# A graph layer on eight cores: the last two tiles loaded in pieces of 896 KB, with three loads in flight

### What is the reference?

```python
def reference(x, adj, W, b):          # x 8192 x 256, adj 8192 x 8192, W 256 x 256
    h = jnp.maximum(_layernorm(x, axis=-1), 0.0)
    A = (adj != 0).astype(x.dtype)
    deg = jnp.sum(A, axis=0)
    return x + A @ (h @ W + b) / deg[:, None]
```

### What does the change do?

The seventh tile comes in 4 loads of 896 KB, the eighth in three of 896 KB and then pieces of 512, 512, 384, 256 and 128 columns (256, 256, 192, 128 and 64 KB). The first four of these loads wait for the load 5, 4, 4 and 3 places ahead of them to land; the next wait for the load 3 places ahead. When the first load of the eighth tile has landed, all five short pieces are issued at once. VectorE makes the flags of the first five pieces of the eighth tile and counts the last three itself; ScalarE's sums write into the space of `h_full`, since they are now 1792 columns wide.

```diff
--- before.py
+++ after.py
@@ -47,7 +47,7 @@
 
 DEG_CHUNK = OTHERS // 4
 
-DEG_PARTS = [[DEG_CHUNK] * 4] * (TILES - 2) + [[DEG_CHUNK // 2] * 8] + [[DEG_CHUNK // 2] * 6 + [768, 640, 384]]
+DEG_PARTS = [[DEG_CHUNK] * 4] * (TILES - 1) + [[DEG_CHUNK] * 3 + [512, 512, 384, 256, 128]]
 assert all(sum(parts) == OTHERS for parts in DEG_PARTS)
 SUMS = 1 + max(len(parts) for parts in DEG_PARTS)
 COL_GAP = 9 * R
@@ -55,8 +55,10 @@
 RING_PIECES = len(DEG_PARTS[TILES - 2])
 LAST_PARTS = DEG_PARTS[TILES - 1]
 LAST_FIRST = [sum(LAST_PARTS[:k]) for k in range(len(LAST_PARTS))]
-LAST_SUMMED = len(LAST_PARTS) - 2
-WINDOW = 5
+LAST_SUMMED = len(LAST_PARTS) - 3
+RING_WINDOWS = (5, 4, 4, 3)
+WINDOW = 3
+assert len(RING_WINDOWS) == RING_PIECES
 
 ROW_PITCH = P * ROW_GROUPS * R + 9 * R
 X_PITCH = P * BATCH * F + 5 * R
@@ -133,7 +135,8 @@
         last_flags = mask[:, 0:OTHERS // R, :].rearrange("p g r -> p (g r)")
         ring_flags = mask[:, OTHERS // R:2 * OTHERS // R, :].rearrange("p g r -> p (g r)")
         flags = sb("flags", [P, 2, DEG_CHUNK], U8)
-        own_flags = sb("own_flags", [P, 2, R], BF16)
+        own_flags = sb("own_flags", [P, R], BF16)
+        summed_flags = h_full[:, :, :, :].rearrange("p a g f -> p a (g f)").bitcast(BF16)
         w_sb = sb("w_sb", [P, FH, F], FP32)
         b_pad = sb("b_pad", [P, F], FP32)
         ones = sb("ones", [P, P], FP16)
@@ -244,11 +247,9 @@
 
                     sp.wait_ge(s_adj_used, n - SLOTS + 1)
                 piece = n - (len(adj_order) - RING_PIECES)
-                if 0 <= piece < WINDOW:
-
-                    sp.wait_ge(*adj_loaded(n - piece - 3 + piece // 2))
-                elif piece >= WINDOW:
-                    sp.wait_ge(*adj_loaded(n - WINDOW))
+                if piece >= 0:
+
+                    sp.wait_ge(*adj_loaded(n - RING_WINDOWS[piece]))
                 if load[0] == "row":
                     sp.dma_start(adj_ring[:, n % SLOTS, 0:ROW_GROUPS * R], rows_from(load[1])).then_inc(s_adj[n % SLOTS], 16)
                 else:
@@ -261,8 +262,8 @@
             for k, (first, length) in enumerate(zip(LAST_FIRST, LAST_PARTS)):
                 if k < WINDOW:
                     sp.wait_ge(*adj_loaded(n - WINDOW + k))
-                else:
-                    sp.wait_ge(s_last[k - WINDOW], 16)
+                elif k == WINDOW:
+                    sp.wait_ge(s_last[0], 16)
                 sp.dma_start(last_in[:, first:first + length], cols_from(TILES - 1, k)).then_inc(s_last[k], 16)
 
             stores = ((0, TILES - 2), (TILES - 2, TILES - 1), (TILES - 1, TILES))
@@ -317,7 +318,7 @@
                 act.wait_ge(*mask_made(t // ROW_GROUPS))
                 if t == 0:
                     act.wait_ge(s_deg_zeroed, 1)
-                nc.scalar.activation(own_flags[:, 0, :], mask[:, t, :].bitcast(FP8), ACT.Copy,
+                nc.scalar.activation(own_flags[:, :], mask[:, t, :].bitcast(FP8), ACT.Copy,
                                      accum_out=deg_parts[:, t, 0:1]).then_inc(s_own, 1)
 
             act.dma_start(w_sb[:, :, :], w.rearrange("p (h f) -> p h f", h=FH)).then_inc(s_w, 16)
@@ -348,7 +349,7 @@
                     act.wait_ge(s_own, TILES)
                 if k >= 2:
                     act.wait_ge(s_summed, k - 1)
-                nc.scalar.activation(own_flags[:, k % 2, 0:DEG_PARTS[t][part]], flags_at.bitcast(FP8), ACT.Copy,
+                nc.scalar.activation(summed_flags[:, k % 2, 0:DEG_PARTS[t][part]], flags_at.bitcast(FP8), ACT.Copy,
                                      accum_out=deg_parts[:, t, 1 + part:2 + part]).then_inc(s_summed, 1)
 
             for part in range(RING_PIECES):
@@ -499,37 +500,38 @@
             add_degrees(0, last - 1)
             make_ring_flags(ring_pieces[1])
             invert_degrees(0, last - 1)
-            for t in range(last - 1):
-                make_ring_flags(ring_pieces[2 + t])
+            for t in (0, 1):
+                finish(t)
+            make_ring_flags(ring_pieces[2])
+            for t in (2, 3):
+                finish(t)
+            make_ring_flags(ring_pieces[3])
+            for t in (4, 5):
                 finish(t)
             make_last_flags(0)
+            add_degrees(last - 1, last)
             make_last_flags(1)
-            add_degrees(last - 1, last)
-            make_last_flags(2)
             invert_degrees(last - 1, last)
-            make_last_flags(3)
             finish(last - 1)
-            for k in range(4, LAST_SUMMED):
+            for k in range(2, LAST_SUMMED):
                 make_last_flags(k)
 
-            k = LAST_SUMMED
-            first, length = LAST_FIRST[k], LAST_PARTS[k]
-            dve.wait_ge(s_last[k], 16)
-            dve.wait_ge(s_deg, deg_steps[0])
+            def count_last(k, flags_at, start, out):
+
+                first, length = LAST_FIRST[k], LAST_PARTS[k]
+                dve.wait_ge(s_last[k], 16)
+                dve.wait_ge(s_deg, deg_steps[0])
+                deg_step(nc.vector.tensor_scalar(flags[:, flags_at, 0:length], last_in[:, first:first + length], 0.0,
+                                                 start, ALU.not_equal, ALU.add, accum_out=out))
+
             dve.wait_ge(s_adj_used, adj_index["deg", last - 2, 3] + 1)
-            deg_step(nc.vector.tensor_scalar(flags[:, 0, 0:length], last_in[:, first:first + length], 0.0, None,
-                                             ALU.not_equal, ALU.add, accum_out=deg_parts[:, last, 1 + k:2 + k]))
+            for k in range(LAST_SUMMED, len(LAST_PARTS) - 1):
+                count_last(k, (k - LAST_SUMMED) % 2, None, deg_parts[:, last, 1 + k:2 + k])
             dve.wait_ge(s_summed, RING_PIECES + LAST_SUMMED)
             dve.wait_ge(s_deg, deg_steps[0])
             deg_step(nc.vector.tensor_reduce(last_sum[:, :], deg_parts[:, last:TILES, :], AX.X, ALU.add))
-
-            k = LAST_SUMMED + 1
-            first, length = LAST_FIRST[k], LAST_PARTS[k]
-            dve.wait_ge(s_last[k], 16)
-            dve.wait_ge(s_deg, deg_steps[0])
-            deg_step(nc.vector.tensor_scalar(flags[:, 1, 0:length], last_in[:, first:first + length], 0.0,
-                                             last_sum[:, 0:1], ALU.not_equal, ALU.add,
-                                             accum_out=deg[:, last:TILES]))
+            k = len(LAST_PARTS) - 1
+            count_last(k, (k - LAST_SUMMED) % 2, last_sum[:, 0:1], deg[:, last:TILES])
             invert_degrees(last, TILES)
             finish(last)
```

### What does the profiler show before the change?

The page is one execution under the profiler, slowest core; times in us unless marked ns, Lnnn a source line. Parts: engine busy times, 40 slices in busy tenths (PEclk is TensorE's granted clock), DMA queues, the critical chain, the costliest instruction groups (busy, mean ns, idle before and its releaser), DMA issues.

```text
span 224.4 us, 2563 instructions; the slowest of 8 cores (221.5 to 224.4 us)
## 1 busy us (share of the span) xinstructions
PE 152.6 (68%) x688; PEld 71.5 (32%) x688; DVE 157.8 (70%) x337; ACT 81.3 (36%) x149; POOL 36.5 (16%) x23
## 2 busy tenths in 40 slices
PE   0049999999999998997999799898769200000000
PEld 0013444444444443443444344343358100000000
DVE  0587887876868785687687878745777786797554
ACT  0366527436353470532415145050230000037780
POOL 1031230330430303123043030223000000000000
PEclk9999999999999999999999999999999955555555
DMA  6999999999999999999999999999999999899994
GB/s 192 280 313 353 336 336 360 335 333 345 334 344 348 324 332 318 336 342 329 348 343 345 342 328 358 336 340 340 342 328 330 337 351 337 269 299 320 332 344 112
DMA packets 14047, 72.77 MB, mean 324 GB/s; under 512 B 1489, under 2 KB 2642, under 8 KB 9938
## 3 DMA queue, kind: packets, MB, share of 16 engines
q1 hardware_dynamic: 13888, 72.36, 96.5%
q10 hardware_dynamic: 146, 0.26, 0.3%
HBM read 71.57 MB, written 1.05 MB: 324 GB/s over the span
## 4 chain that ended last, share of the span: by engine, by line
DMA 82%; DVE 6%; issue 5%; ACT 4%; SPq 2%; DVEq 0%; ACTq 0%
DMA adj_ring<-rows 45%; DMA adj_ring<-cols 31%; DMA h_parts<-cols 6%; ACT h_full L302 4%; DVE flags L425 2%; SPq L253 1%; SPq L240 1%; DVE mask L411 1%; DVE veps L388 1%; DVE shift L404 0%; DVE rstd L401 0%; DVE newt L399 0%; DVE newt L396 0%; DVE flags L530 0%; DVE x_own L453 0%
## 5 line engine op out<-in xcount | busy, mean ns | idle before, releaser
L561 PE MATMUL ps_z<-mask,h_parts 128*128 128x512 fp8e5 x512 | 117.3, 383 | 2.0 <-POOL h_parts L283 1.9
L561 PEld LDWEIGHTS ps_z<-mask,h_parts 128*128 128x128 f16 x512 | 50.2, 99 | 64.8 <-issue 6.3
L411 DVE TENSOR_SCALAR mask<-adj_ring 128x2048 uint8<-128x2048 f32 x32 | 45.3, 1416 | 23.3 <-DMA adj_ring<-rows 23.2
L425 DVE TENSOR_SCALAR_CACHE_REDUCE flags<-adj_ring 128x1792 uint8<-128x1792 f32 x24 | 48.5, 2020 | 16.2 <-DMA adj_ring<-cols 15.9
L283 POOL TENSOR_TENSOR h_parts<-h_full,h_parts 128x1024 f16<-128x1024 f32 x16 | 35.8, 2236 | 115.9 <-ACT h_parts L313 115.9
L550 PE MATMUL ps_count<-mask,ones 128*128 128x512 fp8e5 x128 | 33.7, 386 | 17.4 <-DVE mask L411 17.4
L302 ACT ACTIVATE h_full<-x_ring,shift,rstd 128x256 f32<-128x256 f32 x56 | 29.1, 589 | 25.4 <-DVE shift L404 25.4
L351 ACT ACTIVATE own_flags<-mask 128x896 bf16<-128x896 fp8e5 (+1 forms) x15 | 14.1, 939 | 39.5 <-DVE mask L465 37.2
L550 PEld LDWEIGHTS ps_count<-mask,ones 128*128 128x128 f16 x128 | 12.2, 98 | 33.7 <-issue 20.2
L292 ACT ACTIVATE root<-rvar 128x4 f32<-128x4 f32 x16 | 3.3, 205 | 47.7 <-DVE rvar L390 47.7
L378 DVE BATCH_NORM_STATS2 stats<-x_ring 128x6 f32<-128x256 f32 x56 | 19.6, 414 | 0.1
(11 more groups left out here) (32 smaller groups left out, 48.8 us busy)
## 6 DMA issues: line engine op xcount, KB each, us to landing
adj_ring<-rows SPq DMA_DIRECT2D x32, 1024.0 KB, 20.9
adj_ring<-cols SPq DMA_DIRECT2D x24, 896.0 KB, 18.8
x_ring<-x SPq DMA_DIRECT2D x14, 512.0 KB, 17.7
adj_ring<-cols SPq DMA_DIRECT2D x8, 448.0 KB, 6.9
h_parts<-cols SPq DMA_DIRECT2D x6, 448.0 KB, 6.8
x_own<-x SPq DMA_DIRECT2D x2, 512.0 KB, 5.5
out<-x_own SPq DMA_DIRECT2D x1, 768.0 KB, 7.4
h_parts<-cols SPq DMA_DIRECT2D x1, 384.0 KB, 6.1
```

Source lines behind the costliest of these rows:

```text
L411: nc.vector.tensor_scalar(mask[:, g:g + ROW_GROUPS, :].rearrange("p g r -> p (g r)"), adj_ring[:, n % SLOTS, 0:ROW_GROUPS * R], 0.0, float ...
L425: nc.vector.tensor_scalar(flags[:, i % 2, 0:length], adj_ring[:, n % SLOTS, 0:length], 0.0, None, ALU.not_equal, ALU.add, accum_out=deg_pa ...
L561: last = nc.tensor.matmul(ps_z[fh][ih][:, :], h_part[:, h_slot(g), fh * P:(fh + 1) * P], moving(g, ih), start=(g == 0 and h_part is h_hi), ...
```

### What were the times without the change?

| | |
|---|---|
| time, median of 3 runs | 225.78 us (225.26 to 225.92) |
| the profiled execution: its own time | 225.96 us |
| its span on the slowest core (core 6) | 224.4 us (all cores 221.5 to 224.4) |
| busy: PE, DVE, ACT | 68%, 70%, 36% of the span |
| chain that ended last: DMA, DVE, ACT | 82%, 6%, 4% |
| DMA over the span | 72.77 MB, mean 324 GB/s |
| L425, count of 1792 columns on VectorE | 24 times, 2.02 us each |
| L465 and L472, flags of 896 columns on VectorE | 15 times, about 0.62 us each |
| L411, flags of 2048 columns on VectorE | 32 times, 1.42 us each |
| L351, sum of 896 columns on ScalarE | 0.94 us each |
| L320, sum of 1024 columns on ScalarE | 8 times, 1.04 us each |
| 896 KB loads of `cols`, issue to landing | 18.8 us (median of 24) |
| 448 KB loads of `cols`, issue to landing | 6.9 us (median of 8) |

### What was predicted before the run?

Behind the last matmul the core only streams, so the last landing and the work behind it set the end. Terms -0.7 (dip), -0.4 (lower rate), +0.3 (tail) gave -0.8 us: 225.0 us, range 223.6 to 226.6.

### What happened to the run time?

The edit hardly moved the run time (+0.43%).

The kernel after takes 227.23 us (median; 226.55 to 227.96), the kernel before, run beside it, 226.06 us (225.22 to 227.06). The ratio is 1.0043, with a 95% interval of 1.0027 to 1.0058: about 1.0 us slower, where 0.8 us faster was forecast.

The account below looks back on a forecast made before the run.

Parts of the forecast that it names:

- new entry: Seventh tile's load waits stepping down 5, 4, 4, 3: keeps 2.7 MB in flight, gets back about 0.7 us.
- the stream: Loads behind the last matmul: about 0.7 us back from steadier loading, perhaps 0.4 us from a higher rate.
- The tail: Work behind the last landings: last count 0.3 us shorter, ScalarE probably ends last and loses 0.6 us; net 0.3 lost.
- unfavourable case: Stream gains nothing, ScalarE's 4 us follow a load landing 2.4 us before the end: 227.1 us; slower by over 0.3%: 0.21.
- the dip: Where seven 896 KB loads give way to small ones: engines at 0.60, 228 GB/s for 2 us, costing 0.7 us.
- its other side: Lower rate is shared HBM's, lost stream time is made up, late ScalarE work costs: 227.1 us; over 0.3% slower: 0.21.

Follow-up runs that it names:

- new last tile alone: Against the kernel before: seventh tile kept in eight 448 KB loads with old waits, only the eighth tile as in the change; 231.45 us, ratio 1.0048.
- abrupt entry: Against the kernel after: the seventh tile's loads wait 3, 3, 3, 3 places ahead instead of 5, 4, 4, 3; 230.86 us, ratio 1.0030 to before.

### Why was the prediction wrong?

**The main cause.** The kernel got 1.0 us slower, where 0.8 us faster was forecast, because its last large piece is 896 KB. Its last packet comes only 2.41 us before the last packet of all, and behind it stand 1.09 us of flags on VectorE, then 1.70 us and two times 0.61 us of sums on ScalarE. The final sum of the degrees waits for all of them: it starts 2.43 us behind the last packet read, where it was 1.08 us. With the new last tile alone the kernel took 1.0048 of the time before; with the old last tile behind the new entry it took 0.9996. These two ran on one chip; their core spans, as a mean of eight cores and of all runs, differ by 1.14 us, and the stretch from the last packet to the end by 1.13 us. With one more sum of 0.51 us given to ScalarE the chain grew by 0.51 us, and the kernel took 1.0055.

**Two terms failed.** Between the forecast of -0.8 us and the measured +1.0 lie 1.8 us. The work at the end was put at +0.3 and measured +1.08; the stream was put at -1.1 and measured -0.45 in the traces. The terms are off by 0.8 and 0.65 us, and neither alone makes up the miss.

**The tail: right in mechanism and too small in size.** The prediction said that ScalarE would end last and that this would lose 0.6 us, net 0.3 after the shorter last count. Measured are +1.35 us ahead of the final sum and -0.27 behind it, net +1.08. Two sizes made it up. The distance from the last large load to the last data was put at 2.6 to 4 us; it was 2.41, below that range. And the chain was put at 4 us from the landing; from the flags to the final sum it took 4.42 to 4.43 on every core, and on the slowest core 4.51 from the landing (216.84 to 221.35), since each hand-over to ScalarE and the accumulator reads add to the sum of the lengths. By the distance the prediction named for its unfavourable case, 2.4 us, it had nearly the right size in its own text: 1.6 us lost less 0.3, where 1.35 less 0.27 was measured. That case, with no gain from the stream, was given 227.1 us, 1.3 us above the 225.78 us it started from; 227.23 was measured, 1.0 us above the kernel before beside it. It is close in its mechanism too, except for its reason, a rate limited by memory that the cores share, which no run tested.

The prediction also took ScalarE's sums to be done early in the kernel before. They were on the core whose rows it read (1.2 us), but on six of the eight cores the last one ended only 0.2 to 0.3 us before the final sum started. The slack on ScalarE was already nearly used up. On core 0 of the kernel before, ScalarE and then VectorE:

```profile
219.38 0.19 ACT L351 ACTIVATION_READ_ACCUMULATOR own_flags<-mask 128x1 f32 x1
```
```profile
219.86 0.16 DVE L524 TENSOR_REDUCE last_sum<-deg_parts 128x1 f32<-128x10 f32 x1
```

The single durations were right: flags 1.09 us for 1.1, sum 1.70 for 1.7, 0.61 for 0.6, counts of 0.55, 0.42 and 0.35 for 0.6, 0.4 and 0.3. For the last two there was some luck: the slope that the prediction named, (0.82 - 0.61) / 256 us per column, gives 0.5 and 0.4. The Trainium skill, ScalarE: Activation LUTs, "What ACT_TABLE_LOAD costs", states 0.833 ns for each element of an activation; the trace agrees nearly, (1.70 - 0.61) / 1280 = 0.85 ns.

**The stream: the dip went, the time mostly did not.** The prediction gave the new entry and the larger loads 1.1 us. The dip did vanish: on the core that was slowest before, 228 GB/s became 358 and 319 over the next 16 us became 336. From 10 MB to 4 MB left to read the cores took 0.80 us less (17.67 for 18.47). But the last 4 MB took 0.35 us more (13.20 for 12.85), so 0.45 us is left of 1.1. The same shows where only the waits differed: entered abruptly, with all loads as in the kernel after, the stretch from 10 MB to 4 MB left took 1.46 us more and the last 4 MB 1.06 less, and the mean core span of all runs grew by only 0.17 us. What the prediction called its other side, that the stream makes up for a dip later, holds for most of it, by the mean of the cores. Why it does was not tested. The kernel with the new entry and the old last tile, at 0.9996 (0.9973 to 1.0020), shows no gain that can be told from zero. The Trainium skill, HBM Reference, "Specifications (TRN2)", states that the two cores of a domain share its bandwidth, about 358 GB/s each. Taken as a limit on both cores together, it would let one core run faster while its neighbour dips. This core had 346 and 344 GB/s over the 10 us from 180 to 190 us, near that share, and 373 over 3 us near the end, above it; no run here separates the pairs.

**Short packets were not the cost.** This rival of the main cause fell by the traces alone. In the kernel after, from 195 us on, packets of 512 bytes took 27.7 ns on average, 18.5 bytes per ns, and those of 7168 bytes 345.9 ns, 20.7 bytes per ns; the 512-byte ones are 64 KB of the stream. The Trainium skill, DMA: Bandwidth & Descriptors, "Specifications", states that 512 bytes is the least for full rate, and the trace agrees to within 11%.

**The sum.** The tail at +1.08 and the stream at -0.45 make +0.6 us; the ratio says 1.0 us (0.6 to 1.3). The terms meet it at its lower edge, and fully if the stream gained nothing; the spans of the two profiled executions differ by 1.03 us because the one after was 0.41 us behind before the changed loads could tell. How much the stream gained stays open: in the one pair of traces it is 0.45 us, and the kernel after, run again on another chip, lost only 0.5 us (ratio 1.0021, 1.0000 to 1.0042), with its final sum again 2.40 us behind the last packet.

One run does not fit. With the two short sums taken from ScalarE and given to VectorE, the chain to the final sum was only 0.18 us shorter, as VectorE's own counts then ended last, and the stretch from the large flags to the end was no shorter at all (8.09 against 8.05 us). Yet the kernel took 1.0001 (0.9978 to 1.0025) of the time before. By the traces it is not ScalarE alone but all the work behind the late piece that costs; what made this kernel faster than that was not found.

### What carries over to other kernels?

At the end of a stream, size each piece by what must still happen behind it: the work behind a landing, on all engines in a row, has to fit into the time that the loads after it still take. Here 4.4 us of work stood behind a load with 2.4 us of data after it. Small pieces at the very end do not help if the piece before them is large, and slack on a helper engine should be read on every core, not on the slowest alone. And a dip in one stretch of a stream need not be worth its own length: look at the end of the last packet.

### What did the runs show of the hardware?

- A stretch in which a core's rate fell was followed by one in which it ran faster with the same loads in flight (with the abrupt entry 79 GB/s over 2 us, then 342 where the kernel without the dip had 288, over 8 us on one core; 1.06 us of 1.46 regained over the last 4 MB, mean of 8 cores).
- Moving the two sums of 512 columns from ScalarE to VectorE shortened the chain by only 0.18 us: counts of 512 columns with an accumulator took 0.68 and 0.69 us on VectorE, where its plain flags took 0.42, and ScalarE's sums 0.61.
- The kernel before took 226.06 us in the comparison of the result, and 230.15 and 229.63 us on the two chips of the experiments: 1.8% apart, more than any effect studied here. Only ratios taken on one chip can be compared.
